# Row scatters of a routed FFN, spread over four attention steps instead of three

### What is the reference?

```python
x = x + attn(layernorm(x))          # q = x @ w_q;  k, v = (x @ w_kv_down) @ w_kv_up;  causal softmax;  @ w_out
n = layernorm(x)                    # flat: 4096 tokens x 128
top_vals, top_idx = top_k(n @ Wr, 2)
rw = softmax(top_vals)
h = silu(n @ Wg[e]) * (n @ Wu[e])   # 512 hidden, for each expert e
x = x + sum over the two chosen e of rw_e * (h @ Wd[e]) * 12 ** -0.5
```

### Which lines change?

The eight scatters of a batch go two each to steps 7, 8, 1 and 4, the last two steps being those of the next batch's loop. ScalarE's copy of the rows into `routed[:, 1]`, which overwrites what the last two scatters read, moves from step 4 to step 6 and waits for all scatters of the batch before; the write of `routed[:, 0]` in step 3 waits for all but two of them. Batch 6, whose loop has no step 8, scatters what is left after the last step, and batch 7, handled in the FFN stage, keeps its order.

```diff
-        SCATTERS = {7: (0, 3), 8: (3, 6), 1: (6, 8)}
+        SCATTERS = {7: (0, 2), 8: (2, 4), 1: (4, 6), 4: (6, 8)}
...
             def post_xn2(b):
                 seen(pool, S["rstd2"], 2 * b + 2)
-                seen(pool, S["rows_written"], 16 * (K * NT * min(b, COUNTED) + FILLS + 1))
+                seen(pool, S["rows_written"], 16 * (K * NT * min(b, COUNTED) - 2 * (0 < b < B - 1) + FILLS + 1))
...
-            post_scatter(B - 2, 3, 8)
+            post_scatter(B - 2, SCATTERS[7][1], K * NT)
...
                 if post is not None and k == 5:
                     post_gap(post)
+                if post is not None and k == 6:
+                    post_second(post)
...
             def post_xn2T(b):
                 seen(act, S["xn2T_ready"], b + 1)
                 nc.scalar.activation(xn2T[:, :], post_bank(b), ACT.Copy).then_inc(S["xn2T_copied"], 1)
+
+            def post_second(b):
                 seen(act, S["xn2_done"], 4 * b + 4)
+                seen(act, S["rows_written"], 16 * (K * NT * min(b, COUNTED) + FILLS + 1))
+                seen(act, S["rows_late"], 16 * K * NT * (b - COUNTED))
                 nc.scalar.activation(routed[:, 1, :, 0:C], routed[:, 0, :, 0:C], ACT.Copy).then_inc(S["rows_copied"], 1)
...
                 if j == 4:
                     post_xn2T(B - 1)
+                    post_second(B - 1)
```

### What does the profiler show before the change?

One profiled execution on the slowest core, in us unless ns is written; L12 is line 12 of the kernel. 1 busy time (PEld: TensorE's weight loads), 2 busy tenths in 40 slices (PEclk: granted clock), 3 DMA queues, 4 the chain that ended last, 5 costly groups with the idle time before them and its releaser, 6 DMA issues. The chain is left out here.

```text
span 891.6 us, 20258 instructions
## 1 busy us (share of the span) xinstructions
PE 861.8 (97%) x6565; PEld 679.7 (76%) x6565; DVE 629.1 (71%) x2355; ACT 623.2 (70%) x1618; POOL 591.4 (66%) x597
## 2 busy tenths in 40 slices
PE   7999999999999999999999999999998989999995
PEld 3677777777777777777777777777776989988884
DVE  5677687877787778778778787788888565554442
ACT  4677777777777777777777778766786757655552
POOL 4376566578557946765786569566648688656676
PEclk9999999999999999999999999999999989999997
DMA  6496430010000000000000010000001334333333
GB/s 191 165 348 253 195 108 2 1 31 7 2 11 28 1 1 10 28 2 1 28 11 1 7 31 1 2 10 27 14 14 43 43 52 68 42 47 51 48 50 29
DMA packets 43750, 44.70 MB, mean 50 GB/s; under 512 B 4080, under 2 KB 35696, under 8 KB 43648
## 3 DMA queue, kind: packets, MB, share of 16 engines
q0 software_dynamic: 16528, 26.03, 12.1%
q1 hardware_dynamic: 27120, 17.38, 7.1%
HBM read 15.28 MB, written 28.12 MB: 49 GB/s over the span
## 5 line engine op out<-in xcount | busy, mean ns | idle before, releaser
L395 POOL TENSOR_TENSOR prob<-prob,row_inv 128x512 f32<-128x512 f32 (+3 forms) x256 | 319.5, 1266 | 218.8 <-DVE row_inv L758 218.7
L544 ACT ACTIVATE prob<-prob,neg_max 128x256 f32<-128x256 f32 (+3 forms) x512 | 280.7, 550 | 13.5 <-DVE neg_max L751 3.6
L1214 PE MATMUL low_ps<-PT,v_sb 128*64 128x512 f32 (+3 forms) x1024 | 152.0, 439 | 0.3 <-ACT PT L550 0.3
L1214 PEld LDWEIGHTS low_ps<-PT,v_sb 128*64 128x64 f32 x1024 | 68.1, 136 | 92.3 <-issue 65.9
L763 DVE COPY PT<-low_ps 128x512 f32<-128x512 f32 (+1 forms) x128 | 104.7, 818 | 35.5 <-PE low_ps L1201 33.8
L555 ACT ACTIVATE v_sb<-mid_ps 128x512 f32<-128x512 f32 x64 | 38.2, 597 | 105.5 <-PE mid_ps L1143 105.4
L1059 DVE TENSOR_TENSOR prob<-mid_ps,prob 128x512 f32<-128x512 f32 x71 | 49.1, 691 | 79.4 <-PE mid_ps L1143 42.8
L751 DVE CUSTOM_DVE_ANT_0 prob<-mid_ps,mask 128x128 f32<-128x128 f32 (+1 forms) x256 | 93.5, 421 | 15.9 <-PE top_ps L1187 7.9
L544 ACT ACTIVATION_READ_ACCUMULATOR prob<-prob,neg_max 128x1 f32 x512 | 95.7, 187 | 0.0
L1201 PE MATMUL low_ps<-ident,prob 128*128 128x128 f32 x640 | 91.9, 274 | 3.2 <-DVE PT L763 2.7
L550 ACT ACTIVATE PT<-top_ps 128x1024 f32<-128x1024 f32 x64 | 65.7, 1027 | 39.1 <-PE top_ps L1201 39.1
(11 more groups left out here) (229 smaller groups left out, 1883.3 us busy)
## 6 DMA issues: line engine op xcount, KB each, us to landing
routed_rows<-W_dn POOLq DMA_DIRECT2D x8, 2080.0 KB
X<-routed_rows SPq DMA_DIRECT2D x37, 65.0 KB
X<-routed_rows SPq DMA_DIRECT2D x17, 130.0 KB
X<-in_L_attn_x SPq DMA_DIRECT2D x8, 256.0 KB, 5.6
W_ffn<-in_L_ffn_Wg SPq DMA_DIRECT2D x8, 256.0 KB, 4.9
W_ffn<-in_L_ffn_Wu SPq DMA_DIRECT2D x8, 256.0 KB, 5.1
W_dn<-in_L_ffn_Wd SPq DMA_DIRECT2D x8, 256.0 KB, 4.2
out<-X SPq DMA_DIRECT2D x8, 256.0 KB, 2.3
```

The lines of the kernel that those rows point to most:

```text
L395: nc.gpsimd.tensor_tensor(p_pair(i), p_pair(i), row_inv[:, i, :].unsqueeze(2).to_broadcast([P, 2, P * (i + 1)]), ALU.mult).then_inc(S["nor ...
L544: nc.scalar.activation(p_at(i, h), p_at(i, h), ACT.Exp, bias=neg_max[:, i, h:h + 1], scale=-1.0, accum_out=row_sum[:, i, h:h + 1]).then_in ...
L1214: last = nc.tensor.matmul(y_ps[h * HD:(h + 1) * HD, j * P:T], v_sb[:, half, j, o + h * HD:o + (h + 1) * HD], PT[:, h, j, j:NT, :].rearrang ...
```

### How fast was the old version?

| | us |
|---|---|
| median of 3 runs | 891.94 |
| lowest, highest | 890.40, 893.39 |
| the profiled execution, its own time | 894.1 |
| its span in the profile | 891.6 |

### Did it help?

The kernel needs nearly the same time, 0.47% less.

| | before | after |
|---|---|---|
| median, us (15 runs each) | 891.90 | 887.83 |
| lowest to highest, us | 890.09 to 895.46 | 885.85 to 889.81 |
| ratio after to before | | 0.9953, 95% interval 0.9942 to 0.9963 |
| profiled execution, its span, us | 891.6 | 884.0 |

The kernel became faster by 4.1 us, or 0.47%; the interval of the ratio stands for 3.3 to 5.2 us. The two profiled executions lie further apart, 7.6 us. Of that 1.3 us lies in the first attention step, 16.60 us long before and 15.29 us after, where nothing is scattered; that step took either length in other runs too (15.3 us with only ScalarE's copy moved, 16.6 us with the plain instruction added to the changed kernel).

A forecast was written before the change was run, and what follows sets the result against it. Attention was taken as bound by TensorE, with small waits caused by GpSimd's extra work. Six batches at 0.81 us gave 4.9 us, counted as 3.9 us off 891.9 us: 888.0 us, range 885.3 to 892.5 us.

The forecast's parts named there:

- The third scatter lies on the path: Attention, step 7 into 8: third scatter runs 0.96 us to 430.60 us; block 0's row maxima, after 1.11 us idle, follow.
- The price of a batch: Attention steps 8 and 1: lasting as long as step 2, they save 0.60 + 0.21 = 0.81 us per batch.
- The discount of a fifth: Step 8 also follows VectorE's weight work of step 7, so only 3.9 of 4.9 us over six batches was counted.
- The pair in step 4 is free: Step 4: two scatters of about 1.3 us each, after normalisations end at 395.32 us, end about when step 5 begins.
- The copy on ScalarE moves from slack to slack: Attention stage: ScalarE's copy moves from one step with slack to another; no cost was counted.
- The way to a slower end: Any scatter delays the next step; step 4's pair adds up to 0.6 us per batch, 895.5 us; chance of slower 0.09.

### Why was the prediction nearly exact, and where it was not?

The main cause: three row scatters in a row behind a step's normalisations reach 2.6 us into the next step, and the row maxima of its block 0 (one of a step's four query blocks), which start at 1.62 to 1.64 us where no scatter is near, then often start only with the end of the third, because TensorE's signal that the scores are ready comes late. With three scatters in steps 7 and 8 the maxima started 2.66 us into step 8 and the step took 10.54 us; with two they started at 1.88 us and it took 9.94 us. With the triples put back into the changed kernel (three scatters each in steps 7 and 8, two in step 4, none in step 1), 3.1 of the 4.1 us came back (890.94 us against 887.83).

1. The third scatter lies on the path. Right. The chain is maxima, exponentials, ScalarE's copy of y (the attention output of the step before), output projection on TensorE: with the maxima at 2.66 us the copy of y ended at 6.97 us into the step, with the maxima at 1.88 us at 6.20 us, and TensorE's six waits for it between 200 and 650 us, 2.9 us in all, disappeared. Up to about 1.9 us the delay is hidden behind other work, which is why two scatters cost nothing although they still move the maxima from 1.63 to as late as 1.9 us. But the third scatter doesn't hold the maxima up every time: with the triples in the changed kernel one batch of six lost nothing, its maxima at 1.90 and 1.88 us.

2. The price of a batch, 0.60 us in step 8 and 0.21 us in step 1, each against step 2: 0.81 us. Right as a sum for the traced execution, in which five batches gave back 0.78 to 0.80 us; the split between the steps was particular to the batch that was read, as two other batches lost it all in step 1. In the batch that was read, step 1's 0.21 us belong to maxima at 2.03 us, ahead of the third scatter's end at 2.61 us. The sixth batch gave back 1.57 us, since there the maxima were late in both steps, so that the trace would make it 5.5 us and not 4.9.

3. The discount of a fifth, which took six batches' 4.9 us down to 3.9 us, for VectorE's work on the weights in step 7. This step was wrong. Nothing stayed: step 8 takes 9.94 us with that work in its old place. That 3.9 us came so near the measured 4.1 us is in part luck: the steps behind the triples gave back 5.5 us between the two traces, and the wrong discount stood in for a difference that the prediction didn't consider. The likely reason is that the traced execution of the kernel before lost more than the median one; this is argued and not shown, since there is one trace of each kernel. What the triples cost over the six pairs of steps differs from trace to trace: 5.5 us in the kernel before, 3.9 us with only ScalarE's copy moved, 2.4 us with the triples in the changed kernel. A better reason for a discount would have been that one trace is one draw of a wait that doesn't always happen.

4. The pair in step 4 is free. Right: step 4 took 11.04 to 11.10 us (11.03 to 11.07 before) and step 5 9.94 us, also in two batches where the pair ended 0.9 us inside step 5; the maxima of step 5 started at 1.64 us there.

5. The copy on ScalarE moves from slack to slack. Consistent with what was run: moved alone it gave 891.35 us against 891.91, a ratio of 0.9990 (0.9974 to 1.0006), with steps 4 and 6 unchanged; a gain of a quarter of a per cent isn't excluded by the times. Steps 8 and 1 took 1.6 us less in all in that trace than in the one of the kernel before, which may be another draw of the same waits.

6. The way to a slower end, that any scatter delays the next step. It didn't come about: the pairs cost nothing where they stand. It has a grain of truth: with the pairs of steps 7 and 8 pushed 1 us later by a plain GpSimd instruction ahead of them, the maxima started at about 2.1 us in seven of twelve steps, and three of the six batches lost 0.24 to 0.28 us.

By which way the scatter delays the maxima the traces show in part. It is not GpSimd's being busy: a plain sum of 128x512 in the third scatter's place left both steps at 9.93 to 9.95 us. It is not VectorE's own start either: in the traces of all seven kernels run, 59 steps in each, the maxima start 0.13 us behind the record of the count by which TensorE tells that the scores are ready, and for which they wait. That count comes at 1.48 to 1.51 us where no scatter is near, at 1.74 us in step 8 after the change and at 2.53 us before it, although TensorE's next matmuls start on time (2.12 us into the step before, 2.10 us after). So the signal from TensorE to VectorE comes late. Five small copies put ahead of the maxima agree: they ran without a gap from 1.46 to 1.85 us into step 8, and the idle time came behind them. What stays open is which part of a scatter holds the signal up, and why the same triple does so in one step and not in another.

The Trainium skill, page "SBUF — State Buffer", section "Who interferes with whom", states that VectorE and GpSimd contend only for a shared pair of SBUF ports, and that an instruction with at most one SBUF input, outside VectorE's two-port modes, doesn't take part. The plain sum agrees with it: the maxima, which read PSUM and one tile in SBUF, ran in the midst of it, at 427.21 us between 426.60 and 427.65. By that rule the late start beside a scatter is a delay of another kind, as the late signal shows too.

The maxima start about 0.6 us behind the end of the second scatter in the profile (425.42 and 426.03 us in step 8 after the change). The Trainium skill, page "Perfetto Trace Analysis", section "DMA Instruction — SWDGE (GPSIMD)", states that the profile's end of such a DMA is the end of descriptor generation and not of the data's movement. The trace agrees: the packets of that scatter run from 425.99 to 426.53 us. But they begin after TensorE's count, recorded at 425.89 us, so the moving of that scatter's data is not what held this signal up.

### What carries over to other kernels?

When an engine with slack issues extra work at a step's end, look at how far into the next step it reaches and which early instruction there starts right at its end; the work is free as long as that start stays within the slack (here up to about 1.9 us of the step) and costs beyond it (here about 0.2 us with the start at 2.03 us, 0.60 us at 2.66 us). Where a wait falls in different steps in different batches of one trace, take its price as one draw, and look at more batches or executions before it is discounted for another reason. When an instruction starts late, look up when the count that it waits for was recorded: that tells a late signal from a late start.

### What was not expected of the hardware?

An indirect scatter of 128 rows of 520 bytes took GpSimd 0.95 to 1.13 us in the attention steps, plus 0.30 us to the next. While scatters ran, TensorE's count for VectorE was recorded up to 1.1 us later than in steps without them, with TensorE's own matmuls on time, and block 0's maxima started as much later; a plain GpSimd instruction of 1.05 us had no such effect. With scatters at the same place to within 0.05 us the maxima started either at 1.64 or at 2.1 us (the pairs pushed later), and either at about 2.0 or at 2.5 to 2.7 us (the triples).
